# Four row tiles at once over half rows of the context, with one ring of x tiles and weights laid out by the host

**Trace summary.** The page is one execution under the profiler, slowest core; times in us unless marked ns, Lnnn a source line. Parts: engine busy times, 40 slices in busy tenths (PEclk is TensorE's granted clock), DMA queues, the critical chain, the costliest instruction groups (busy, mean ns, idle before and its releaser), DMA issues. The chain is left out here.

```text
span 421.7 us, 7130 instructions
## 1 busy us (share of the span) xinstructions
PE 355.9 (84%) x2352; PEld 207.1 (49%) x2352; DVE 314.9 (75%) x732; ACT 260.8 (62%) x240; POOL 85.6 (20%) x74
## 2 busy tenths in 40 slices
PE   0075569489898999989898999999999999999974
PEld 0032324265545454645555565656565656565552
DVE  2469994889877878787878777777777777676684
ACT  1757796578868585868777465656555565656150
POOL 1000000222222040403122222222313231314030
PEclk9999759779999999999999999999999999999986
DMA  4999980269474645465552322222322222312022
GB/s 143 331 400 426 427 371 2 99 209 307 185 234 133 210 145 189 181 184 173 195 203 101 100 103 101 99 99 99 99 99 99 99 99 99 102 50 101 0 101 100
DMA packets 22240, 68.51 MB, mean 162 GB/s; under 512 B 3204, under 2 KB 3716, under 8 KB 20100
## 3 DMA queue, kind: packets, MB, share of 16 engines
q1 hardware_dynamic: 22216, 68.20, 45.3%
HBM read 51.42 MB, written 16.78 MB: 162 GB/s over the span
## 5 line engine op out<-in xcount | busy, mean ns | idle before, releaser
L538 PE MATMUL ps_main<-q,q1T 128*128 128x512 f16 x928 | 212.1, 379 | 0.0
L538 PEld LDWEIGHTS ps_main<-q,q1T 128*128 128x128 f16 x928 | 87.7, 98 | 101.0 <-issue 7.0
L404 ACT ACTIVATE h_hi<-x,small_tile 128x1024 f16<-128x1024 f32 x32 | 39.4, 1233 | 61.6 <-DVE small_tile L825 61.6
L350 POOL TENSOR_TENSOR h_lo<-work,h_hi 128x1024 f16<-128x1024 f32 x31 | 66.7, 2151 | 46.1 <-ACT work L408 44.3
L809 DVE SCALAR_TENSOR_TENSOR x<-ps_main,small_tile,xt 128x512 f32<-128x512 f32 x60 | 44.7, 746 | 24.2 <-DMA out_x<-x 14.8
L787 DVE BATCH_NORM_STATS2 small_tile<-xt 128x6 f32<-128x512 f32 x64 | 40.7, 682 | 19.8 <-DMA xt<-in_x 19.8
L344 POOL TENSOR_TENSOR small_tile<-small_tile 128x1 f32<-128x1 f32 x16 | 8.8, 551 | 200.8 <-DVE small_tile L821 200.8
L390 ACT ACTIVATE x_byte<-xt,small_tile 128x1024 uint8<-128x1024 f32 x32 | 38.1, 1233 | 16.2 <-DVE small_tile L803 16.2
L814 DVE BATCH_NORM_STATS2 small_tile<-x 128x6 f32<-128x512 f32 x64 | 44.3, 692 | 1.7
L883 DVE TENSOR_TENSOR x<-ps_delta,x 128x512 f32<-128x512 f32 x64 | 42.3, 683 | 2.7 <-PE ps_delta L604 2.7
L383 ACT ACTIVATE ctx_stage<-ctx_stage,small_tile 128x1024 uint8<-128x1024 f32 x32 | 38.7, 1233 | 3.4 <-DMA ctx_stage<-in_ctx 3.4
(11 more groups left out here) (97 smaller groups left out, 367.8 us busy)
## 6 DMA issues: line engine op xcount, KB each, us to landing
xt<-in_x SPq DMA_DIRECT2D x32, 512.0 KB, 3.8
q<-in_ctx SPq DMA_DIRECT2D x16, 1024.0 KB, 18.0
ctx_stage<-in_ctx SPq DMA_DIRECT2D x32, 512.0 KB, 5.4
out_x<-x SPq DMA_DIRECT2D x64, 256.0 KB, 2.2
x<-in_L_ffn_A SPq DMA_DIRECT2D x1, 512.0 KB
x<-in_L_ffn_B SPq DMA_DIRECT2D x1, 512.0 KB, 14.9
small_tile<-in_L_xattn_x_scale SPq DMA_DIRECT2D x2, 0.5 KB, 4.0
small_tile<-in_L_xattn_x_zp SPq DMA_DIRECT2D x2, 0.5 KB, 4.3
```

The costliest lines, as they stand in the source:

```text
L350: nc.gpsimd.tensor_tensor(h_lo[:, h, :], work[:, h, :], h_hi[:, h, :], ALU.subtract).then_inc(h_lo_ready, 1)
L404: nc.scalar.activation(h_hi[:, h, :], x1[:, b % 2, half(h)], ACT.Identity, bias=h_bias[:, :], scale=h_rstd[:, :]).then_inc(h_hi_ready, 1)
L538: mm = pe.matmul(acc[:, :], q1T[:, b % 2, k, :], q2[:, batch(b), k, cols(n)], start=(k == 0), stop=(k == KT - 1))
```

**Old kernel.**

- median of three runs: 423.47 us
- the profiled execution: 423.39 us
- its span, first to last instruction: 421.7 us
- TensorE busy: 355.9 us (84%)
- VectorE busy: 314.9 us (75%)
- ScalarE busy: 260.8 us (62%)
- GpSimd busy: 85.6 us (20%)
- mean granted TensorE clock: 0.958 of full

**Computes.**

```python
# x: (2, 1024, 2048), ctx: (2, 2048, 2048), float32; A: (4, 16, 2048), B: (4, 2048, 16), Wr: (4, 2048)
def fake_quant(v, s, z):
    return (clip(round(v / s + z), 0, 255) - z) * s

x = x + tanh(g_xattn) * (fake_quant(layernorm(x), s1, z1) @ fake_quant(ctx, s2, z2))

h = layernorm(x)
logits = h @ Wr.T                       # four experts
gates = softmax(logits, all but the best two at -inf)
mid = einsum('tf,erf->ter', h, A)       # rank 16 each
delta = sum over e of gates[e] * (mid[e] @ B[e].T) * 4
x = x + tanh(g_ffn) * delta
```

**Modification.** While batch 0's context arrives, four tiles are worked on at once, each in two banks: first over the left halves of all sixteen rows, then over the right halves. All eight banks serve as accumulators then. The x tiles live in one ring of five, in which the result is built in place, instead of two tiles of x and two of the result. Context halves are staged where codes of batch 1 will stand later, and their bytes in two small buffers; sixteen halves of batch 1 are loaded ahead, before the first output is stored. The host lays out A, the router and B; A and the router are scaled by powers of two and split in two float16 parts, where there were three bfloat16 ones, so that the two products with them have 136 and 68 columns instead of 204 and 136. The gain goes into B. Several half-wide instructions become full-wide, output is stored in halves of a row, and the orders on all engines are new: written out up to tile 8 and regular from tile 9 on. The second stages of tiles 0 to 3 follow after the four tiles' products.

```diff
-        ctx_stage = sb("ctx_stage", [P, STAGES, HALF], F32)
-        xt = sb("xt", [P, 2, D], F32)
-        x1 = sb("x1", [P, 2, D], F32)
-        q1T = sb("q1T", [P, 2, KT, P], F16)
+        xr = sb("xr", [P, RING, D], F32)
+        q1T = sb("q1T", [P, FIRST, KT, P], F16)
...
         lora_bT = sb("lora_bT", [P, N], F32R)
-        a_parts = sb("a_parts", [P, KT, 3, J], BF16)
+        a_parts = sb("a_parts", [P, KT, 2, J], F16)
...
+        first_banks = [ps_turn, [ps_mid, ps_gate], ps_delta, ps_main]
         def product_bank(b, n):
+            return first_banks[b][n % 2] if b < FIRST else ps_main[n % 2]
+        def parts_done(b, n):
+            if b >= FIRST:
+                return NB * b + n + 1
+            return 2 * b + n + 1 + (2 * FIRST - 2 if n >= 2 else 0)
+        def place(i):
+            return (0, i % KT, i // KT) if i < 2 * KT else (1, (i - 2 * KT) // 2, i % 2)
+        late_unit = (8, 9, 10, 11, 12, 13, 14, 15, 16, 13, 14, 15, 14, 15, 15, 16)
+        unit_of = [i % KT for i in range(3 * KT)] + list(late_unit)
+        def unit_turn(i):
+            had = [j for j in range(i) if unit_of[j] == unit_of[i]]
+            return (had[-1] if had else None), len(had)
...
+        staged = q2[:, 1, :, :].bitcast(F32)
+        spare_unit = q1T[:, 3, :, :].rearrange("p k m -> p (k m)").bitcast(F32)
+        work = [work0[:, :], q1T[:, 1, :, :].rearrange("p k m -> p (k m)").bitcast(F32)]
+        x_pair = x_byte[:, :].bitcast(F16)
+        a_raw = xr[:, RING - 1, 0:KT * J]
+        b_raw = h_parts[:, :, :].rearrange("p c n -> p (c n)").bitcast(F32)
+        def stage(i):
+            return spare_unit if unit_of[i] == UNITS - 1 else staged[:, unit_of[i], :]
...
+            def load_x(b, h):
+                if b == RING - 1:
+                    sp.wait_ge(a_ready, 1)
+                wait(sp, out_stored[b % RING], 32 * (b // RING))
+                sp.dma_start(xr[:, b % RING, half(h)], x_rows[bass.ts(b, P), half(h)]).then_inc(x_loaded[b % RING][h], 16)
+            def load_row(i):
+                batch_of, k, h = place(i)
+                before_it, _ = unit_turn(i)
+                if before_it is not None:
+                    sp.wait_ge(row_scaled, before_it + 1)
+                elif unit_of[i] == UNITS - 1:
+                    sp.wait_ge(main_done, parts_done(3, 3))
+                sp.dma_start(stage(i), ctx_pairs[(KT * batch_of + k) // 2, k % 2, :, half(h)]).then_inc(row_loaded[unit_of[i]], 16)
...
+            def store(b, h):
+                sp.wait_ge(out_ready, NB * b + 2 * h + 2)
+                sp.dma_start(out_rows[bass.ts(b, P), half(h)], xr[:, b % RING, half(h)]).then_inc(out_stored[b % RING], 16)
+            sp.dma_start(par[:, :], params.unsqueeze(0).to_broadcast([P, 6])).then_inc(par_loaded, 16)
+            load_x(0, 0)
...
+            load_x(3, 0)
+            load_x(3, 1)
+            for i in range(6, 16):
+                load_row(i)
+            load_a()
+            for i in range(16, 20):
+                load_row(i)
+            load_b()
+            for i in range(20, 32):
+                load_row(i)
+            load_x(4, 0)
+            load_x(4, 1)
+            for i in range(32, 48):
+                load_row(i)
...
+            for b in range(STEADY, TILES):
+                for h in range(2):
+                    store(b - 2, h)
+                if b + 3 < TILES:
+                    load_x(b + 3, 0)
+                    load_x(b + 3, 1)
+            for h in range(2):
...
+            def split_a():
+                a_view = a_raw.rearrange("p (k j) -> p k j", j=J)
+                pool.wait_ge(a_loaded, 16)
+                pool.wait_ge(a_scale_ready, 1)
+                nc.gpsimd.tensor_tensor(a_view, a_view, scales[:, 1, :].unsqueeze(1).to_broadcast([P, KT, J]), ALU.mult).then_inc(a_part_step, 1)
+                pool.wait_ge(a_part_step, 1)
+                nc.gpsimd.tensor_copy(a_parts[:, :, 0, :], a_view).then_inc(a_part_step, 1)
+                pool.wait_ge(a_part_step, 2)
+                nc.gpsimd.tensor_tensor(a_parts[:, :, 1, :], a_view, a_parts[:, :, 0, :], ALU.subtract).then_inc(a_ready, 1)
...
+            def scale_row(i):
+                act.wait_ge(row_loaded[unit_of[i]], 16 * (unit_turn(i)[1] + 1))
+                wait(act, row_coded, i - 1)
+                nc.scalar.activation(c_byte[:, i % 2, :], stage(i), ACT.Identity,
                                      bias=par[:, 3:4], scale=inv_s[:, 1:2]).then_inc(row_scaled, 1)
...
+            def copy_q1T(b):
+                act.wait_ge(q1_turned, b + 1)
+                if b >= FIRST:
+                    last_user = {FIRST: 0, FIRST + 1: 2}.get(b, b - 2)
+                    act.wait_ge(main_done, parts_done(last_user, NB - 1))
+                nc.scalar.activation(q1T_of(b).rearrange("p (j two) m -> p j two m", two=2),
+                                     as16(turn_bank(b), U8).rearrange("p (j m two) -> p j two m", m=P, two=2),
                                      ACT.Identity, bias=neg_centre[:, 0:1], scale=1.0).then_inc(q1T_ready, 1)
...
+            def product(b, n, k, general):
...
+                mm = pe.matmul(product_bank(b, n)[:, :], q1T_of(b)[:, k, :], q2[:, batch(b), k, cols(n)],
+                               start=(k == 0), stop=(k == KT - 1))
+                if k == KT - 1:
+                    mm.then_inc(main_done, 1)
+            def rows(b, h, first, end, general):
+                if first == 0:
+                    wait_q1T(pe, b)
+                    if h == 1:
+                        pe.wait_ge(x1_ready, parts_done(b, 1))
+                    elif b == FIRST - 1:
+                        pe.wait_ge(a_scale_ready, 1)
+                for k in range(first, end):
+                    pe.wait_ge(row_coded, h * KT + k + 1)
+                    for n in (2 * h, 2 * h + 1):
+                        product(b, n, k, general)
+            def main(b, n, general, first=0, end=KT):
+                if first == 0:
+                    pe.wait_ge(x1_ready, parts_done(b, n - 2) if n >= 2 else parts_done(b - 1, n + 2))
+                    if n == 0:
+                        wait_q1T(pe, b)
+                for k in range(first, end):
+                    if b == PER_B and n % 2 == 0:
+                        pe.wait_ge(row_coded, 2 * KT + 2 * k + n // 2 + 1)
+                    product(b, n, k, general)
...
+            def mid_hi(b, h):
+                pe.wait_ge(hiT_ready, 2 * b + h + 1)
                 if h == 0:
...
                 for k in range(HK):
                     kk = h * HK + k
...
+                turn_q1(0, 0)
+                rows(0, 0, 0, 4, general)
+                turn_q1(1, 0)
+                rows(0, 0, 4, 5, general)
+                rows(1, 0, 0, 1, general)
+                turn_q1(2, 0)
+                rows(0, 0, 5, 6, general)
...
+                rows(2, 0, 14, 16, general)
+                rows(3, 0, 11, 16, general)
+                rows(0, 1, 0, 4, general)
...
+                rows(3, 1, 7, 16, general)
+                turn_hi(0, 0)
+                turn_hi(0, 1)
+                main(4, 0, general, 0, 9)
+                mid_hi(0, 0)
+                main(4, 0, general, 9, 13)
+                turn_lo(0, 0)
...
+                main(4, 3, general, 13, 15)
+                turn_lo(2, 0)
+                main(4, 3, general, 15, 16)
+                mid_hi(2, 1)
+                turn_gate(1, 5)
+                turn_lo(2, 1)
+                mid_lo(2, 0)
+                delta(1, 0)
+                delta(1, 1)
+                mid_lo(2, 1)
+                turn_hi(3, 0)
+                turn_hi(3, 1)
...
+                mid_lo(3, 1)
+                turn_q1(5, 3)
+                turn_hi(4, 0)
+                turn_hi(4, 1)
+                main(5, 0, general, 0, 8)
+                mid_hi(4, 0)
+                main(5, 0, general, 8, 9)
+                turn_gate(3, 6)
+                main(5, 0, general, 9, 15)
+                mid_hi(4, 1)
+                delta(3, 0)
+                delta(3, 1)
...
+                for b in range(STEADY, TILES):
+                    main(b, 0, general, 0, 4)
+                    delta(b - 2, 0)
+                    delta(b - 2, 1)
+                    main(b, 0, general, 4)
+                    delta(b - 2, 2)
+                    delta(b - 2, 3)
+                    main(b, 1, general)
+                    turn_hi(b - 1, 0)
+                    turn_hi(b - 1, 1)
+                    main(b, 2, general, 0, 10)
+                    mid_hi(b - 1, 0)
+                    turn_lo(b - 1, 0)
+                    mid_hi(b - 1, 1)
+                    turn_lo(b - 1, 1)
+                    main(b, 2, general, 10)
+                    if b < LAST:
+                        turn_q1(b + 1, b - 1)
+                    mid_lo(b - 1, 0)
+                    mid_lo(b - 1, 1)
+                    main(b, 3, general, 0, 14)
+                    turn_gate(b - 1, min(b + 2, TILES))
+                    main(b, 3, general, 14)
```

(213 more changed lines are left out.)

1438 lines of the change are left out of this document (838 added, 600 removed).

**Forecast.** It took TensorE to bound the kernel from 100 us on, DMA loading before. Four products to 84 us, twelve more (175) and sixteen second stages (88) make 347; plus 14 serial end, 20 waiting, 6 gaps: 387, predicted 388, range 375 to 402.

**Outcome.** The edit saved 7.1% of the run time.

The changed kernel takes 393.75 us, median of four runs (392.57 to 394.12), against 423.38 us (422.93 to 424.0): a ratio of 0.929 (95% interval 0.927 to 0.932). The profiled execution has a span of 392.0 us, against 421.7. The prediction of 388 us, with 375 to 402 as its range, was 5.75 us too low.

A forecast was written before the change was run, and what follows sets the result against it.

The forecast's parts named there:

- That the time won at the start reaches the end: Loading stretch: TensorE, busy 22.6 of 40 us from 20 to 60 us, is filled with four tiles' work; kernel faster, chance 0.94.
- the way to the other side: Loading stretch held up by VectorE and ScalarE, products end near 105 us, middle loses 40: 425 us; slower, chance 0.04.
- The products of four tiles end near 84 us: Start: 256 main matmuls at 0.229 us, 58.5 us, from some 20 us on, with gaps for the context's arrival.
- the sum: Whole kernel: 347 us with all products and second stages, 361 with the serial end, 387 with waiting and small gaps.
- The narrower products save 0.6 us on each of 16 tiles: Second stages: narrower products with A save 0.6 us a tile, so one takes 5.5 us and sixteen 88 us.
- From 100 us on the kernel before is bound by TensorE: Kernel before, from 100 us on: TensorE sets the pace, busy for 99.06 us from 300 to 400 us.
- the middle: From 84 us to tile 8: TensorE needs about 97 us, VectorE owes 123 us, ScalarE nearly as much.
- TensorE waits 20 us in the middle for VectorE's and ScalarE's work: From 84 us to tile 8: 20 us charged as waiting, as VectorE owes 123 us against TensorE's 97.
- The tail: Kernel's end: the last tile's serial end adds some 14 us, from 347 to 361.

**Why the prediction was nearly right, and where it was wrong.**

**The main cause of the gain.** The kernel went from 423.4 to 393.75 us, and the largest part of it is the work on four tiles while batch 0's context arrives. With tiles 2 and 3 put behind that stretch and the rest of the change kept, the kernel took 407.9 us, 14.1 more; from 40 to 80 us TensorE then did 108 instructions instead of 182, at nearly the same DMA rate (some 420 against 408 GB/s). The second part is the narrower products with A: with 204 and 136 columns put back the kernel took 402.8 us, 9.0 more. Some 6.5 us of the 29.6 are left if the two are simply added, which the runs don't prove one may. A candidate is the new place of the low products, ahead of which TensorE idled for 13.0 us before and for 1.3 now; that was not run by itself.

The profiled executions show where the gain arises. The last sums of tiles 8 and 15 in the kernel before, then in the changed one:

```profile
253.73 0.75 DVE L809 SCALAR_TENSOR_TENSOR x<-ps_main,small_tile,xt 128x512 f32<-128x512 f32 x1
399.08 0.75 DVE L809 SCALAR_TENSOR_TENSOR x<-ps_main,small_tile,xt 128x512 f32<-128x512 f32 x1
```

```profile
229.86 0.74 DVE L1154 SCALAR_TENSOR_TENSOR xr<-ps_main,small_tile,xr 128x512 f32<-128x512 f32 x1
366.81 0.74 DVE L1154 SCALAR_TENSOR_TENSOR xr<-ps_main,small_tile,xr 128x512 f32<-128x512 f32 x1
```

The changed kernel leads by 23.9 us at tile 8 and by 32.3 at tile 15; behind that it takes 25.2 us to the end, against 22.6 before, and so gives 2.6 back. With tiles 2 and 3 put later, tile 8's last sum came 14.4 us later, and with the wide products 0.8, so some 9 of the 23.9 us belong to parts of the change that no run isolates.

**That the time won at the start reaches the end: right.** The prediction named, as the way to the other side, a loading stretch that ends at 105 us and a middle that loses 40, for 425 us. A loading stretch that ends at 106, forced by putting two tiles later, cost what it delayed (15 us at the products' end, 14 at the kernel's), and the kernel took 407.9 us.

**The products of four tiles end near 84 us: mis-sized by 6.6 us.** They ended near 90.6 to 91. The first main matmul ran at 23.4 us and not at 20, and TensorE then waited 2.4 us for tile 1's transposed codes and 2.9 us for two codings of rows; 5.5 us of the sum's 84 were meant for such gaps. What the sum left out is the slow start: 18 of the main matmuls before 35.3 us stand 0.43 us apart, against 0.22 later, some 3.8 us more, while the granted clock of 20 to 40 us was 0.91. The first eight take 3.57 us, where eight later ones, from 40.91 us, take 1.89:

```profile
23.40 3.57 PE L642 MATMUL ps_turn<-q,q1T 128*128 128x512 f16 x8 [4.49 <-issue]
```

The two codings that TensorE waited for were held up by GpSimd, which split A at that time:

```profile
45.28 3.64 DVE L1093 TENSOR_SCALAR q<-c_byte,small_tile 128x1024 f16<-128x1024 uint8 x2
50.87 2.75 DVE L1093 TENSOR_SCALAR q<-c_byte,small_tile 128x1024 f16<-128x1024 uint8 x1
```

```profile
45.51 2.86 POOL L381 TENSOR_TENSOR xr<-xr,scales 128x1088 f32<-128x1088 f32 x1 [10.65 <-DVE scales L1139]
48.44 1.43 POOL L383 CAST a_parts<-xr 128x1088 f16<-128x1088 f32 x1
49.95 3.12 POOL L385 TENSOR_TENSOR a_parts<-xr,a_parts 128x1088 f16<-128x1088 f32 x1
```

**The narrower products save 0.6 us on each of 16 tiles: two errors that nearly cancelled.** A tile in TensorE's steady part saves 0.89 us (20.56 against 19.67 us from one tile's last sum to the next's), nearer to the 1.05 us by which the two products' busy time per tile shrank (50.3 to 33.5 us for 16 tiles). But the tiles up to the middle's end save almost nothing: with the wide products the last sum of tile 8 came 0.8 us later, and only from there on did the loss grow, by 6.1 us up to tile 15 and 1.2 behind it. That is 8.1 us between the profiled executions and 9.0 between the medians, against 9.6 in the sum.

**From 100 us on the kernel before is bound by TensorE: true from tile 8 on only.** The prediction read it from the stretch of 300 to 400 us, where TensorE is busy for 99.06 us over 700 instructions. From 100 to 200 us it is not:

```profile
100.00:200.00 100.00, 92.41 (x632) 52.83 (x631) 79.13 (x185) 75.41 (x73) 24.08 (x19) 1.00 0.57 190
```

The sum doesn't use this step for the middle, so the forecast did not suffer from it.

**TensorE waits 20 us in the middle for VectorE's and ScalarE's work: the size was right (18.4 us from 90 to 200 us), the reason was wrong, and this is the step that failed.** It is luck that the size came out. The prediction added up the work that VectorE and ScalarE owe (123 us and nearly as much in a stretch of 97) and took the excess as waiting. With 11 us of VectorE's statistics taken out, the kernel took 393.5 us, no less. With some 13 us of ScalarE's scaling taken out it took 391.7, which is hardly outside the scatter. What holds the middle, for about half of those 18.4 us, is that VectorE's instructions stand still beside GpSimd's: ten of them between 90 and 200 us, 12.4 us together, among them short ones of the gate chain, which turns a tile's products with A into weighed gates (the weighing takes 0.21 us at best, 2.07 beside a low part of h, GpSimd's subtraction of 2.13 us). With GpSimd filling zeros in place of computing the low part for seven tiles, the kernel took 384.8 us, 8.9 less; with the fills made about as long as the work that they replaced it took 384.8 us again. (Some of that second figure is a better start: from the last of the four tiles' sums to tile 8's last sum, the short fills save 9.2 us and the long ones 6.8.) So VectorE's busy time there was partly a wait: a coding, which the prediction took at 26 us for 32, or 0.81 us, takes 0.74 us undisturbed and up to 2.13 beside a low part. With the zero fills TensorE is still idle for 10 to 12 us from 90 to 200 us, and what causes these no run shows. The kernel before had low parts as long and just one VectorE instruction stretched in that time, by 1.0 us, so its trace alone, on which the prediction rests, gave little sign of this.

The Trainium skill's page "SBUF — State Buffer", section "SBUF: two separate sides", tells the mechanism: VectorE and GpSimd share one pair of ports under an exclusive lock. Whichever comes first holds it for its whole instruction and the other is blocked: a GpSimd instruction on one side; on the other a VectorE instruction in a two-port mode, or, against a GpSimd instruction that reads SBUF, one with two operands in SBUF. The trace agrees: the coding of bytes was stretched to 2.13 us, the two-operand product of `mids` to 1.86 and the weighing to 2.07, each beside a GpSimd read; in the runs with zero fills for tiles 0 to 6 neither the weighing nor the product of `mids` ever took over 0.23 us, while codings, which have one operand, were still stretched beside fills (to 1.54 us at most). Which mode the coding is in, no run here shows.

**The tail: 6 us too small.** The sum allowed 14 us behind the last tile's share of TensorE, which with that share of 5.5 us is 19.5 us from the end of the last main product. It took 25.3 us (from 366.7 to 392.0). No row stood behind the 14 us; the kernel before shows 22.6 us from its last sum of a main product to its end, where the changed one has 25.2. In its tail TensorE waits for VectorE's sums of tile 14, 1.7 and 4.4 us, ahead of the last tile's transpositions. With the two products concerned put later, these transpositions began 4.1 us sooner, but the kernel took 392.3 us, 1.4 less and within the scatter, as 2.7 of the 4.1 us were lost again behind. So that wait is at most a small part of the miss. The granted clock behind 366.7 us is 0.69, which the sum did not price (0.74 behind the last sum of the kernel before). How much the rest of the tail owes to what remained open.

The misses add up: 6.6 us at the start and 5.8 in the tail are late, and the 276.1 us between them are 7.4 shorter than in the sum, which gives the 5.0 us by which the span of 392.0 passes the sum's 387 (388 was predicted, between 375 and 402). That the total came so near is in part luck, as these misses cancel.

**What to carry to other kernels.**

An engine that is busy for 94% of a stretch is a suspect, not the culprit: look first whether single instructions of it take longer than the same ones elsewhere, and what another engine does at that time. A saving on an engine counts only in the stretches where that engine sets the pace, so give each saving by stretch (here the narrower products gave 0.89 us a tile in one and 0.1 in another). And work moved into a stretch that waits for DMA reaches the end only if what follows doesn't wait for something else; delaying two tiles' work and looking how much of the delay arrives measures that directly.

**What the runs showed of the hardware that was not expected.**

GpSimd's reads cost more through VectorE than through their own time: a low part of 2.13 us stretched a VectorE instruction of 0.21 us to 2.07. With a zero fill of 1.0 us in its place just one instruction in 110 us was stretched, by 0.3 us, and with two such fills in a row four were, all codings, by 2.3 us together. And of the 12.4 us that VectorE lost so, 8.9 came back at the end, while 11 us of plain VectorE work taken away brought back nothing. That points to where in the chain an instruction stands as what counts; no run moved one instruction alone to show it.
